# One-core fused attention and FFN kernel: wide gate products, moved bias products, warm-up matmuls, another loop order and bank plan

## The chip, the cores and the metric

The kernel runs on one core of one Trainium2 chip. The metric is device time in microseconds (us) of one execution; lower is better. Times are given as the median of several executions.

## The reference, cut to what matters

The input is 64 sequences of 64 tokens with 128 features, and a context of the same shape. First comes a gated cross attention (4 heads of 32), then six layers of windowed attention (16 heads of 64) and a feed-forward part (FFN). What the change touches:

```
x = layernorm(x);  ig = [x, ctx, ctx] @ Wi + bi;  fg = [x, ctx, ctx] @ Wf + bf     # 8 gate columns in all
cs = cumsum(log_sigmoid(fg));  log_D[s,t] = cs[s] - cs[t] + ig[t], t <= s          # per head
C = (q k^T / sqrt(32)) * exp(log_D - max log_D);  h = C v / (max(|sum C|, exp(-max log_D)) + 1e-6)
x1 = x + headwise_norm(h) * scale                                                 # then six times:
x = attn(shift(x)) + x            # qkv, l2norm(q), l2norm(k), rotary, 64x64 banded softmax per head, Wo
x = (a * gelu(gate)) @ W2 + b2 + x,   [a, gate] = (norm(shift(x)) * g + bln) @ W1 + b1
```

The result is layernorm(x1), put through the six layers, plus x1. The shift b1 + bln @ W1 is called the bias product below; it is one vector per layer.

## The kernel before, in words

**Tiles.** Two sequences make a tile of 128 tokens, two tiles make a pair of 256 tokens. A layer has 16 pairs, six layers have 96 (PAIRS). Every engine has its own program, written out by hand as `step(k, q, L)`: in step k, TensorE (L787) and VectorE (L1543) project and rotate pair k and work on the later stages of pairs k-1 to k-4; ScalarE (L1124) and GpSimd (L452) run the same pipeline with their index one higher. The engines meet only through counting semaphores. An operation that is queued behind a waiting one on its engine waits too. SyncE's queue holds the loads of the next layer's weights and the output.

**PSUM.** There are eight banks: P0, P1, P2, T0, S0, S1 (together `S_`, for scores and probability transposes) and O0, O1 (for values). `UNIT[a][u]` names the bank of projection u (0 to 3 are q and k, 4 and 5 are v) of tile a; `TURN[a][u]` that of the transposes; UPB, WOB, CEB, DNB those of the w1 products, output product, FFN centring and variance, and w2 products. The lists behind each call in the step, such as `(v_evac, k - 1, 4 * k - 1)`, are waits that keep a bank free: v_evac counts copies of v, rope_done rotaries (units 0 to 3 of each tile), te_done copies of transposes, s_sub subtractions of the row maximum, pt_evac copies of the probability transposes, ot_evac copies of the values, resid and ffn_done the two residual additions.

**The stages of a pair.** TensorE projects with three fp32r matmuls per unit (L669 to L671). ScalarE squares q and k (L1012), VectorE sums them (L1406), rotates (two operations, L1416 and L1419) and runs nine small Newton operations (L1421). GpSimd adds (L426) and scales (L435). TensorE transposes (L681), ScalarE copies (L1031), TensorE multiplies the scores (L692, L698), VectorE takes maximum (L1460) and subtracts (L1469), ScalarE exponentiates (L1040), VectorE sums (L1477) and inverts, GpSimd normalises (L444), TensorE transposes (L711), ScalarE copies (L1049), TensorE multiplies values (L729), ScalarE copies (L1060), TensorE multiplies by Wo (L742), VectorE adds (L1498). The FFN follows: centring (L751), square (L1079), variance (L758), logarithm and exponential, scaling (L1506), w1 (L771), GELU (L1106), w2 (L784), residual (L1523). GELU and exponential live in different activation tables; ScalarE loads a table twice a step (L854, L1106).

**Ahead of the loop.** There are eight units of 512 tokens. First the layernorm of x, with a transposed copy of x and of the context and the gates of each unit: `gate_products` (L530) takes 128 columns of x or context as the stationary operand and the 8 gate columns as the moving one. Then `scan_step`s (L1285 to L1303) make cumulative sums and maxima. Then `weight_rows` (L553) and VectorE's `log_weights` (L1306) build log_D in two banks, which are exponentiated (L922), multiplied with the scores (L1327) and used in `mixed_values` (L590, matmuls at L604); the normalised result is added to x, normalised again and transposed (L616). `bias_products` (L543, matmuls at L550) run around the last two of these transposes, and `add_biases` (L1251) after them.

Of the kernel before, what the change touches and what calls it, by code (L numbers as in the profile page):

```python
# [68 lines left out]
def transformer_program(nc, x, ctx_in, wgate, bgate, outnorm, wqkv, qscale, kscale, wo, w1, w2, vec,  # L69
                        rot_c, band_c, causal_c, out):  # L70
    with ExitStack() as stack:
# [6 lines left out]
        def sem(name):  # L78
# [78 lines left out]
        gexp = [arena[:, 8320:9344], arena[:, 9344:10368], flat_es[:, 0:1024]]  # L157
        gpk = arena[:, 10368:10880].rearrange("p (f n) -> p f n", f=4)
        gro = g8(arena[:, 10880:11904])
        band_f = arena[:, 11904:11968]  # L160
        early_v = vt[:].rearrange("p a n -> p (a n)")
        centred = [early_v[:, 0:512], early_v[:, 512:1024]]
        hmix = [early_v[:, 1024:1536], early_v[:, 1536:2048]]
        early_s = sq[:].rearrange("p a n -> p (a n)")
        hsq = [early_s[:, k * 528:(k + 1) * 528].rearrange("p (c n) -> p c n", n=XD + 1) for k in range(2)]
        psq = [early_s[:, k * 528:k * 528 + 512] for k in range(2)]
        x1sq = early_s[:, 1056:1568]
# [4 lines left out]
        a_tok, em_tok, onorm = tiny[:, 0:128], tiny[:, 128:256], tiny[:, 256:384]  # L172
# [8 lines left out]
        w1_all = [flat_es[:, 1024:1706], pT[:, 0, 0:682], pT[:, 1, 0:682]]  # L181
# [15 lines left out]
        xt_mm, ct_mm, xt_kept, ct_kept, gates_mm, gates_kept = map(  # L197
            sem, ("xt_mm", "ct_mm", "xt_kept", "ct_kept", "gates_mm", "gates_kept"))
        c_summed, c_meaned, c_centred = map(sem, ("c_summed", "c_meaned", "c_centred"))

        scan_step, a_mm, a_kept, em_mm, em_kept = map(sem, ("scan_step", "a_mm", "a_kept", "em_mm", "em_kept"))

        rows_mm, g_added, g_exp, scored, weighted, mixed_mm = map(
            sem, ("rows_mm", "g_added", "g_exp", "scored", "weighted", "mixed_mm"))
# [95 lines left out]
        def _(sp):  # L300
# [20 lines left out]
            for layer in range(DEPTH):  # L321
                sp.dma_start(w1_all[layer], w1[layer]).then_inc(ld_bias, 16)
            sp.dma_start(wo_s[:], wo[0]).then_inc(ld_wo, 16)
            sp.dma_start(w1_raw[:], w1[0]).then_inc(ld_w1, 16)
            sp.dma_start(w2_s[:], w2[0]).then_inc(ld_w2, 16)
            with sp.Fori(0, DEPTH - 1) as L:
# [7 lines left out]

                sp.wait_ge(w1_ready, L + 1)
# [12 lines left out]
        def _(pool):  # L348
# [16 lines left out]

            def output_scale(u):
# [5 lines left out]
                gps.tensor_tensor(g3(hmix[u % 2], D), g3(hmix[u % 2], D), mid(onorm[:], 4), ALU.mult).then_inc(h_scaled, 1)  # L372

            def first_residual(u):
# [4 lines left out]
                gps.tensor_tensor(xtok[:, tiles(u)], xtok[:, tiles(u)], hmix[u % 2], ALU.add).then_inc(x1_made, 1)  # L379
# [72 lines left out]
            def step(k, q, L):  # L452
# [10 lines left out]
                scale_qk(k - 2, 1, 2)  # L463
                stationary_lo(k - 1, 1, local(q, 1))
                split_lo_at(q, 2, L, 5)
                rotary_sum(k - 2, 1, 3)
                scale_qk(k - 2, 1, 3)
                rotary_sum(k - 1, 0, 0)
                rotary_sum(k - 1, 0, 1)
                rotary_sum(k - 1, 0, 2)  # L470
                rotary_sum(k - 1, 0, 3)
                rotary_sum(k - 1, 1, 0)
                split_lo_at(q, 1, L, 0)
                normalise(k - 2, 0)
                rotary_sum(k - 1, 1, 1)
                split_lo_at(q, 1, L, 1)
                normalise(k - 2, 1)
# [3 lines left out]
            for u in range(UNITS):  # L481
                centre_values(u)
# [21 lines left out]
        def _(pe):  # L504
# [15 lines left out]

            def norm_transposes(u):
# [3 lines left out]
                for k in range(4):  # L525
                    last = nc.tensor.transpose(TP[u % 2][:, k * 128:(k + 1) * 128], centred[u % 2][:, k * 128:(k + 1) * 128],
# [3 lines left out]
            def gate_products(u):  # L530
# [4 lines left out]
                pe.wait_ge(ct_kept, u + 1)  # L535
# [310 lines left out]
        def _(act):  # L846
# [48 lines left out]
            for u in range(UNITS + 2):  # L895
# [8 lines left out]
                if unit(u - 1):  # L904
                    keep_norm(u - 1)
# [735 lines left out]
```

## Time and profile before

| | us |
|---|---|
| median of 3 executions | 3013.07 (3012.09 to 3014.18) |
| profiled execution | 3015.32 |
| its span, first to last instruction | 3013.5 |
| mean granted TensorE clock in it | 0.984 |

The profile shows one execution. PE is TensorE's matmuls, PEld its weight loads, DVE is VectorE, ACT ScalarE, POOL GpSimd, SP SyncE. L12 is line 12 of the kernel. A row of the timeline gives start, duration, engine, line, operation, the tiles written and read, the shape, how many instructions were merged, and in brackets the idle time before them and what ended it. An fp32 matmul is recorded as two instructions. Matmuls are pipelined, so a recorded one ends later than the next one starts; start to start is what one costs.

### The profile page before, as it was taken

What the parts mean: (1) busy time and instruction counts of PE and PEld (TensorE: products, weight loads), DVE (VectorE), ACT (ScalarE), POOL (GpSimd) and SP (SyncE); (2) the same over time, 40 slices, a digit from 0 to 9 for tenths busy, and PEclk for the clock granted to TensorE, in tenths of its full rate; (3) what the DMA queues carried; (4) which work ended last, traced back from release to release, by engine and by line L of the source; (5) the groups of instructions that cost most, each with busy time, mean ns of one, the idle gap of its engine ahead of it and who ended that gap; (6) DMA issues with size and microseconds to landing.
All of it is one profiled execution on the core that took longest, in us unless ns stands there. A gap on an engine that the chain in (4) does not pass through costs nothing.

```text
span 3013.5 us, 107450 instructions
## 1 busy us (share of the span) xinstructions
PE 2836.8 (94%) x38748; PEld 2298.8 (76%) x38748; DVE 2627.5 (87%) x4740; ACT 2316.3 (77%) x4228; POOL 2347.8 (78%) x2199
## 2 busy tenths in 40 slices
PE   7889999999999999999999999999999999999998
PEld 6767777777777777777777777777777777777776
DVE  5589898998989898988989898898989898988985
ACT  3467878878787878778787878878787887788785
POOL 1588888887888887788887878787788888787883
PEclk9599999999999999999999999999999999999999
DMA  4000000000000000000001000000000000000001
GB/s 134 23 2 2 0 0 0 0 14 26 1 0 0 0 14 25 2 0 0 0 2 37 2 0 0 0 1 14 26 1 0 0 1 14 5 1 0 0 0 29
DMA packets 23086, 28.27 MB, mean 9 GB/s; under 512 B 6480, under 2 KB 19792, under 8 KB 22096
## 3 DMA queue, kind: packets, MB, share of 16 engines
q1 hardware_dynamic: 22864, 25.34, 2.7%
q8 instruction: 136, 2.23, 0.3%
q14 instruction: 86, 0.70, 0.1%
HBM read 23.24 MB, written 2.10 MB: 8 GB/s over the span
## 4 chain that ended last, share of the span: by engine, by line
PE 73%; ACT 12%; issue 9%; DVE 3%; POOL 2%; ACTq 1%; DMA 0%; POOLq 0%; SPq 0%; DVEq 0%
PE o L742 10%; PE s L698 6%; PE s L711 6%; PE p L669 4%; PE p L681 4%; PE o L784 4%; PE o L729 3%; ACT vt L1021 3%; PE p L670 3%; PE p L671 3%; PE o L681 3%; PE s L681 3%; PE p L771 3%; PE o L771 2%; ACT oT L1060 2%
## 5 line engine op out<-in xcount | busy, mean ns | idle before, releaser
L426 POOL TENSOR_TENSOR arena<-arena 128x512 f32<-128x512 f32 x768 | 968.1, 1281 | 27.2 <-POOL xs_lo L415 19.6
L435 POOL TENSOR_TENSOR arena<-arena,rinv 128x512 f32<-128x512 f32 x768 | 778.1, 1044 | 187.5 <-DVE rinv L1445 168.8
L444 POOL TENSOR_TENSOR es<-es,sinv 128x1024 f32<-128x1024 f32 x192 | 365.5, 1903 | 285.7 <-DVE sinv L1486 285.7
L1406 DVE TENSOR_REDUCE ss<-sq 128x8 f32<-128x512 f32 x768 | 504.1, 677 | 1.3 <-ACT sq L1012 1.3
L669 PE MATMUL p<-w_hi,xs_hi 128*128 128x512 f32 x576 | 283.0, 491 | 115.0 <-ACT vt L1021 82.7
L1416 DVE TENSOR_TENSOR arena<-p,tabs 128x512 f32<-128x512 f32 x288 | 197.1, 684 | 198.3 <-ACT sq L1012 198.2
L742 PE MATMUL o<-oT,wo_s 128*128 128x256 f32 x1536 | 347.1, 379 | 0.0
L1012 ACT ACTIVATE sq<-p 128x512 f32<-128x512 f32 x288 | 177.1, 615 | 193.6 <-PE p L671 193.0
L742 PEld LDWEIGHTS o<-oT,wo_s 128*128 128x128 f32 x1536 | 291.3, 190 | 43.2
L1040 ACT ACTIVATE es<-es 128x1024 f32<-128x1024 f32 x192 | 202.5, 1055 | 97.4 <-DVE es L1469 97.2
L1460 DVE TENSOR_REDUCE smax<-s 128x16 f32<-128x1024 f32 x192 | 235.0, 1224 | 9.1 <-PE s L698 8.9
L669 PEld LDWEIGHTS p<-w_hi,xs_hi 128*128 128x128 f32 x576 | 109.4, 190 | 173.4 <-ACT vt L1021 122.5
L1477 DVE TENSOR_REDUCE ssum<-es 128x16 f32<-128x1024 f32 x192 | 233.2, 1215 | 1.1 <-ACT es L1040 1.1
L670 PE MATMUL p<-w_lo,xs_hi 128*128 128x512 f32 x576 | 230.5, 400 | 0.0
L1469 DVE TENSOR_TENSOR es<-s,smax 128x1024 f32<-128x1024 f32 x192 | 230.1, 1199 | 0.0
L698 PEld LDWEIGHTS s<-kT,qT 64*64 64x64 f32 x12288 | 196.6, 134 | 43.5 <-issue 43.5
L671 PE MATMUL p<-w_hi,xs_lo 128*128 128x512 f32 x576 | 229.0, 398 | 0.0
L1049 ACT COPY pT<-s 128x1024 f32<-128x1024 f32 x192 | 194.4, 1012 | 40.1 <-PE s L711 40.1
L729 PE MATMUL o<-pT,vt 64*64 64x64 f32 x12288 | 223.9, 222 | 0.0
L698 PE MATMUL s<-kT,qT 64*64 64x64 f32 x12288 | 223.0, 221 | 0.0
L711 PE MATMUL s<-ident,es 128*128 128x128 f32 x1536 | 204.7, 276 | 5.4 <-POOL es L444 5.3
L1060 ACT COPY oT<-o 128x512 f32<-128x512 f32 x384 | 208.0, 603 | 0.0
(232 smaller groups left out, 7443.1 us busy)
## 6 DMA issues: line engine op xcount, KB each, us to landing
w_raw<-in_wqkv SPq DMA_DIRECT2D x6, 1536.0 KB, 7.2
wo_s<-in_wo SPq DMA_DIRECT2D x6, 512.0 KB, 3.7
out_x<-xtok SPq DMA_DIRECT2D x8, 256.0 KB, 3.0
w_raw<-in_w SPq DMA_DIRECT2D x6, 341.0 KB, 4.0
xtok<-in_x SPq DMA_DIRECT2D x3, 512.0 KB, 7.2
arena<-in_ctx SPq DMA_DIRECT2D x3, 512.0 KB, 7.1
w_s<-in_w SPq DMA_DIRECT2D x6, 192.0 KB, 2.4
oT<-in_w SPq DMA_DIRECT2D x3, 341.0 KB, 6.8
```

Of the source, the lines that this page charges most:

```text
L426: gps.tensor_tensor(ad[:, c, :], cr[:, c, :], ur[:, c, :], ALU.add).then_inc(add_done, 1)
L435: gps.tensor_tensor(g3(ad[:, c, :], DH), g3(ad[:, c, :], DH), bc(rinv[:, 8 * c:8 * c + 8], DH), ALU.mult).then_inc(rv_done, 1)
L444: gps.tensor_tensor(g3(es[:, a, :], S), g3(es[:, a, :], S), bc(sinv[:, a, :], S), ALU.mult).then_inc(pn_ready, 1)
L669: mm(bk[:], xh, wh, start=True, stop=False)
L670: mm(bk[:], xh, wl, start=False, stop=False)
L671: mm(bk[:], xl, wh, start=False, stop=True).then_inc(qkv_mm, 1)
L681: last = nc.tensor.transpose(bk[:, k * 128:(k + 1) * 128], ad[:, 4 * a + u, k * 128:(k + 1) * 128], ident[:])
L698: last = mm(SC[h][HALVES[x], c:c + 64], qT[HALVES[h], a, K, s * 64:s * 64 + 64], kT[HALVES[h], a, K, s * 64:s * 64 + 64], start=False, sto ...
L711: last = nc.tensor.transpose(S_[:, b * 128:(b + 1) * 128], es[:, a, b * 128:(b + 1) * 128], ident[:])
L729: last = mm(OT[s][HALVES[h], K * 64:K * 64 + 64], vt[HALVES[s], a, hd * DH:(hd + 1) * DH], pT[HALVES[s], a, c:c + 64], start=True, stop=True)
L742: last = mm(WOB[:, 0:256], wo_s[:, k, :], oT[:, k, :], start=(k == 0), stop=(k == 7))
L1406: v.tensor_reduce(ss[:, 8 * c:8 * c + 8], g3(sq[:, u, :], DH), AX_X, ALU.add).then_inc(ss_red, 1)
```

## The change

Ahead of the loop: a unit's gates become two products with the 8 gate columns stationary and 512 tokens moving, whose 8 rows ScalarE copies out and TensorE turns back; ScalarE's copy of the transposed context goes to VectorE, VectorE's normalisation to GpSimd; `log_weights` goes, and two products of `gro[:, 3, :]` with chosen columns of the identity do its addition in the bank; ScalarE exponentiates from the banks; bf16 matmuls are added that nothing reads (`warm`). hmix and hsq have one buffer in place of two, and many early buffers lie elsewhere. In the loop: another bank plan and another order on all four engines; the bias products stand in step 1 behind its first projection, `add_biases` at the start of VectorE's step 1. w1 of layer 0 is loaded before the others and serves for its bias product, and `scale_w1(0)` runs in mixing unit 6. A table load of ScalarE's step is left out while no GELU has run.

```diff
-        UNIT = ((P[0], P[1], S0, O1, P[2], P[0]), (O0, T0, P[1], T0, P[1], S1))
-        TURN = ((T0, P[2], O0, S1), (P[1], O1, P[1], S1))
-        UPB = (O0, P[1], P[2])
-        WOB, CEB, DNB = O1, T0, O1
+        UNIT = ((P[2], T0, O1, O0, P[0], P[2]), (P[1], O1, P[1], T0, P[2], S1))
+        TURN = ((O0, P[0], S1, S0), (P[2], T0, O1, T0))
+        UPB = (P[0], S0, P[1])
+        WOB, CEB, DNB = T0, P[1], O0
...
+            def warm(n):
+                for k in range(n):
+                    mm(OT[0], identb[:], identb[:].unsqueeze(1).broadcast_to([128, 4, 128]), start=True, stop=True)
...
-                for k in range(4):
-                    o = SC[u % 2][:, 8 * k:8 * k + 8]
-                    mm(o, xlT[u][:, k * 128:(k + 1) * 128], wg[:, 0, :], start=True, stop=False)
-                    last = mm(o, cT[u][:, k * 128:(k + 1) * 128], wg_kv[:], start=False, stop=True)
+                mm(SC[u % 2][0:8, :], wg[:, 0, :], xlT[u], start=True, stop=False)
+                mm(SC[u % 2][0:8, :], wg_kv[:], cT[u], start=False, stop=True).then_inc(gates_mm, 1)
...
+                for h in range(2):
+                    chosen = ident[:, 64 * h + 8 * u:64 * h + 8 * u + 8].unsqueeze(2).broadcast_to([128, 8, 64])
+                    mm(TP[h][:, :], gro[:, 3, :], chosen, start=False, stop=True, skip_group_check=True)
...
+            pe.wait_ge(small_ready, 1)
+            warm(10)
+            for u in range(UNITS + 3):
                 if unit(u):
                     context_transposes(u)
+                if u == 0:
+                    warm(6)
+                if u == 1:
+                    warm(4)
...
             x1_transposes(UNITS - 2)
-            bias_products(range(4, DEPTH))
+            pe.wait_ge(x1_kept, UNITS - 1)
+            warm(12)
             x1_transposes(UNITS - 1)
```

`warm(4)` also stands ahead of the first transposes of the scan and ahead of `weight_rows(0)`. The new step of TensorE (its bank waits left out):

```
project(k,0,0)  bias_products_at(q, L)  transposes(k-1,0,0)  project(k,0,1)  transposes(k-1,0,1)  project(k,0,2)
transposes(k-1,0,2)  ffn_centre(k-3)  transposes(k-1,0,3)  project(k,0,3)  transposes(k-1,1,0)  ffn_var(k-3)
transposes(k-1,1,1)  scores(k-1,0)  project(k,0,4)  transposes(k-1,1,2)  project(k,0,5)  transposes(k-1,1,3)
ffn_down(k-4)  scores(k-1,1)  project(k,1,0)  out_product(k-2)  project(k,1,1)  prob_transposes(k-1,0)
project(k,1,2)  project(k,1,3)  values(k-1,0)  prob_transposes(k-1,1)  ffn_up(k-3,0)  project(k,1,4)
ffn_up(k-3,1)  values(k-1,1)  project(k,1,5)  ffn_up(k-3,2)
```

Of ScalarE (weight splits left out; x is stationary_hi, sq square_qk, v evacuate_v, t evacuate_t):

```
x(k-1,0) sq(k-2,1,1) evacuate_pt(k-3,0) ffn_input(k-4) sq(k-2,1,2) sq(k-2,1,3) v(k-2,0,0) v(k-2,0,1) evacuate_pt(k-3,1)
evacuate_ot(k-3,0) ffn_gelu(k-5,0) v(k-2,1,0) evacuate_ot(k-3,1) ffn_gelu(k-5,1) ffn_gelu(k-5,2) scale_w1_at exp_ln_tables(k-5)
sq(k-1,0,0) v(k-2,1,1) sq(k-1,0,1) t(k-2,0,0) t(k-2,0,1) sq(k-1,0,2) t(k-2,0,2) ffn_square(k-4) t(k-2,0,3) sq(k-1,0,3)
t(k-2,1,0) t(k-2,1,1) x(k-1,1) ffn_ln(k-4) t(k-2,1,2) ffn_rstd(k-4) t(k-2,1,3) exponent(k-2,0) sq(k-1,1,0) exponent(k-2,1)
```

Of VectorE (r is rotary, ss sum_squares):

```
add_biases_at(q, L) new_tables_at r(k,0,0) ss(k,0,0) r(k,0,1) ss(k,0,1) r(k,0,2) ss(k,0,2) r(k,0,3) row_max(k-1,0) row_shift(k-1,0)
ss(k,0,3) ffn_residual(k-4) new_vectors_at ffn_scale(k-3) row_sum(k-1,0) row_max(k-1,1) row_inverse(k-1,0) row_shift(k-1,1)
r(k,1,0) row_sum(k-1,1) residual(k-2) row_inverse(k-1,1) r(k,1,1) ss(k,1,0) ss(k,1,1) ss(k,1,2) ss(k,1,3) r(k,1,2)
newton_ops(k) ffn_hidden(k-3,0) r(k,1,3) ffn_hidden(k-3,1) ffn_hidden(k-3,2)
```

On GpSimd `stationary_lo(k-1,1)` moves from behind `scale_qk(k-2,1,2)` to behind `rotary_sum(k-1,0,0)`, and each `normalise` goes ahead of one more sum or weight split. SyncE waits for vec_ready as well before it loads the next w1.

## Rows read from the trace of the kernel before

**Rows 1.** The page: busy time, share of the span, instructions.

```profile
PE 2836.8 (94%) x38748; PEld 2298.8 (76%) x38748; DVE 2627.5 (87%) x4740; ACT 2316.3 (77%) x4228; POOL 2347.8 (78%) x2199
```

**Rows 2.** Who waited for whom: us in total, times, longest.

```profile
PE p L669 <- ACT vt L1021: 82.7, 91, 1.8
```

**Rows 3.** Timeline of TensorE, one step in layer 3: start, duration.

```profile
1604.30 0.50 PE L669 MATMUL p<-w_hi,xs_hi 128*128 128x512 f32 x1
...
1606.28 0.50 PE L669 MATMUL p<-w_hi,xs_hi 128*128 128x512 f32 x1 [1.02 <-ACT vt L1021]
...
1611.91 0.39 PE L692 MATMUL s<-band,twin 64*128 64x512 bf16 x2
...
1613.32 0.70 PE L758 MATMUL t<-fsq,ones 128*128 128x256 f32 x2
...
1616.13 1.46 PE L784 MATMUL o<-fh,w_s 128*128 128x256 f32 x6
...
1621.76 3.62 PE L742 MATMUL o<-oT,wo_s 128*128 128x256 f32 x16
1625.21 1.04 PE L711 MATMUL s<-ident,es 128*128 128x128 f32 x8
1626.08 1.03 PE L771 MATMUL p<-fxn,w_s 128*128 128x256 f32 x4
...
1633.41 0.50 PE L669 MATMUL p<-w_hi,xs_hi 128*128 128x512 f32 x1
```

**Rows 4.** Timeline of TensorE: the first projection.

```profile
150.10 0.77 PE L669 MATMUL p<-w_hi,xs_hi 128*128 128x512 f32 x1 [4.80 <-POOL xs_lo L415]
```

**Rows 5.** Timeline of TensorE: start of the last full step.

```profile
2928.77 0.49 PE L669 MATMUL p<-w_hi,xs_hi 128*128 128x512 f32 x1
```

**Rows 6.** Timeline of ScalarE around the same step.

```profile
1603.72 1.28 ACT L854 ACT_TABLE_LOAD   x1
...
1629.98 1.01 ACT L1049 COPY pT<-s 128x1024 f32<-128x1024 f32 x1 [0.35 <-PE s L711]
1630.89 1.08 ACT L1060 COPY oT<-o 128x512 f32<-128x512 f32 x2
1631.85 0.62 ACT L1021 COPY vt<-p 128x512 f32<-128x512 f32 x1
```

**Rows 7.** Timeline of VectorE in the same step.

```profile
1613.46 1.22 DVE L1460 TENSOR_REDUCE smax<-s 128x16 f32<-128x1024 f32 x1
1614.60 0.68 DVE L1406 TENSOR_REDUCE ss<-sq 128x8 f32<-128x512 f32 x1
```

**Rows 8.** Timeline of GpSimd in the same step: seven scalings.

```profile
1603.35 7.06 POOL L435 TENSOR_TENSOR arena<-arena,rinv 128x512 f32<-128x512 f32 x7 [1.82 <-DVE rinv L1445]
```

**Rows 9.** Timeline of TensorE: the first projection of layer 3.

```profile
1545.84 0.63 PE L669 MATMUL p<-w_hi,xs_hi 128*128 128x512 f32 x1 [4.12 <-issue]
```

**Rows 10.** Timeline of TensorE: context transposes of two gate units in succession.

```profile
19.28 1.09 PE L518 MATMUL p<-ident,arena 128*128 128x128 f32 x4
...
24.56 1.09 PE L518 MATMUL p<-ident,arena 128*128 128x128 f32 x4
```

**Rows 11.** The chain of waits: mixed values of two units (start, us).

```profile
116.82 3.64 PE o L604 x64
...
125.46 3.63 PE o L604 x64
```

**Rows 12.** Timeline of TensorE: mixed values at the full clock.

```profile
68.26 2.06 PE L604 MATMUL o<-arena 64*64 64x33 f32 x64
```

**Rows 13.** Windows: length, busy PE PEld DVE ACT POOL, PEclk, DMA share, GB/s.

```profile
80.00:90.00 10.00, 8.70 (x230) 7.48 (x216) 6.30 (x16) 5.37 (x16) 5.98 (x6) 0.50 0.01 2
```

**Rows 14.** The chain of waits: part of the bias products.

```profile
139.99 4.35 PE p L550 x24
```

**Rows 15.** Timeline of VectorE: step 0, first rotary and last Newton operation.

```profile
152.49 0.69 DVE L1416 TENSOR_TENSOR arena<-p,tabs 128x512 f32<-128x512 f32 x1 [7.45 <-ACT sq L1012]
...
167.74 0.23 DVE L1445 SCALAR_TENSOR_TENSOR rinv<-nwt 128x64 f32<-128x64 f32 x1
```

More of the change, by code:

```diff
@@ L627, in _ @@
                     gate_products(u - 2)
+                if unit(u - 3):
+                    gate_transposes(u - 3)
+            pe.wait_ge(gates_kept, 2 * UNITS)
+            warm(4)
             pe.wait_ge(scan_step, 4)
@@ L920, in weights_exp @@
                     return
-                act.wait_ge(g_added, u + 1)
-                fn(gexp[u % 3], gexp[u % 3], ACT.Exp).then_inc(g_exp, 1)
+                act.wait_ge(rows_mm, u + 1)
+                since(act, mixed_mm, u - 2)
+                for k in range(2):
+                    last = fn(gexp[u % 3][:, k * 512:(k + 1) * 512], TP[k][:], ACT.Exp)
+                last.then_inc(g_exp, 1)
+                if u == 0:
+                    act.wait_ge(em_mm, 1)
+                    fn(em_tok, OT[0][:, 0:128], ACT.Exp).then_inc(em_kept, 1)
             def mixed_square(u):
@@ L928, in mixed_square @@
                 act.wait_ge(h_sized, u + 1)
-                since(act, h_summed, u - 1)
+                since(act, h_summed, u)
                 for k in range(2):
-                    last = fn(hsq[u % 2][:, 8 * k:8 * k + 8, 0:XD], g3(OT[k][:, 0:264], 33)[:, :, 0:XD], ACT.Square)
+                    last = fn(hsq[:, 8 * k:8 * k + 8, 0:XD], g3(OT[k][:, 0:264], 33)[:, :, 0:XD], ACT.Square)
                 last.then_inc(h_squared, 1)
@@ L1211, in _ @@
             tt(twin[:, 64:128], ident[:, 0:64], ident[:, 64:128], ALU.add)
-            tt(centring[:], ident[:], ones[:], ALU.subtract)
+            tt(centring[:], ident[:], ones[:], ALU.subtract).then_inc(small_ready, 1)
             def x_sum_of(u):
@@ L1303, in _ @@
             ts(gro[:, 5, :], gro[:, 4, :], -1.0, None, ALU.mult).then_inc(scan_step, 1)
-            def log_weights(u):
-                if not unit(u):
-                    return
-                dve.wait_ge(rows_mm, u + 1)
-                if u == 0:
-                    dve.wait_ge(a_kept, 1)
-                since(dve, mixed_mm, u - 2)
-                for k in range(2):
-                    a = heads(a_tok, u)[:, k, :]
-                    last = tt(g3(gexp[u % 3][:, k * 512:(k + 1) * 512], S), g3(TP[k][:], S), bc(a, S), ALU.add)
-                last.then_inc(g_added, 1)
             def weighted_scores(u):
@@ L1394, in _ @@
                        ALU.mult).then_inc(tabs_ready, 1)
-                    v.tensor_copy(ss[:, 0:1], ones[:, 0:1]).then_inc(small_ready, 1)
-            add_biases()
             def sum_squares(p, a, u):
```

306 lines of the change are left out of this document (161 added, 145 removed).

## The prediction

> **What bounds the kernel now.** I read the busy shares first, then who waits for whom, then the timelines of one step. TensorE is busy for 94% of the span, VectorE for 87%, GpSimd for 78%, ScalarE for 77% [rows 1]: nearly, not wholly, a TensorE-bound loop. Its one repeated idle stretch ends with ScalarE's copy of v out of a bank: 91 waits, 82.7 us [rows 2]. A step lasts 1633.41 - 1604.30 = 29.11 us [rows 3]. Its first two projections start 1.98 apart [rows 3], where one that follows another directly needs three matmuls at 0.235, 0.70; the mean wait of 0.91 [rows 2], to which 0.17 of a last matmul's tail is to be added, says 1.1. So TensorE's own work is about 28.0 a step. The rest of the span: 150.1 before the first projection [rows 4], and 3013.5 - 2928.8 = 84.7 from the start of the last full step, drain and output included [rows 1, 5].
>
> **The loop's new order, walked round once.** The arithmetic in steps 5 to 15 of a layer is unchanged, so only waits can go. TensorE's blocks, start to start in rows 3: projection 0.70 after a projection, 0.79 elsewhere; four transposes 0.35; band plus scores 1.41; w2 products 1.30; output product 3.45; probability transposes 0.87; w1 products 0.68 (four instructions of 0.215 less overlap, as in the 16 of the output product), values 1.10 with 0.10 for the carried wait. End to end in the new order they give about 27.5, since the scores no longer follow a w1 product. That is the lower end.
>
> Then I looked for a circle of waits that takes longer. Time 0 is the start of the second tile's scores.
> 1. TensorE: scores 1.41, projection 0.80, output product 3.45, projection 0.79, probability transposes 0.87, two projections 0.70 and 0.88, values 1.10, second probability transposes to their end 1.09: 11.1 [rows 3].
> 2. ScalarE: probability copy 0.91, first oT copy 0.96, table load 1.28, GELU 0.37, v copy 0.47, second oT copy 0.96, two GELUs 0.9, table load 1.28: the first square starts 7.2 later, at 18.3 [rows 6]. Before the change only one of the two loads stood between these transposes and the copy that TensorE waited for.
> 3. ScalarE goes on with seven operations at 0.47, and the FFN's square takes 0.39: done at 22.1 [rows 6].
> 4. TensorE's variance product waits for it: 0.54, transposes and their turn 0.53, scores 1.41, projection 0.79, transposes 0.35, projection 0.79, transposes 0.4, w2 products 1.30, and the second scores again: 6.1 to 6.2 more, 28.3 [rows 3].
>
> VectorE closes a second circle: from the end of the first square at 19.0 three rotaries (1.2, two operations of 0.60 each), two sums of squares (0.60), the fourth rotary, row maximum 1.14 and subtraction 1.22 reach the second scores at 28.1 [rows 7]. Its branch to the values of tile 0, which now wait for the rotary of unit (1,1) because both use bank O1, comes at 8.95 where TensorE wants 8.9: a tie. GpSimd has eight scalings (1.01 apart), eight sums (1.25), two normalisations (1.9) and the xs_lo pairs, 24 us a step, and 0.4 us to spare at its nearest due time [rows 8]. So I take 28.35 a step in place of 29.1, 0.75 less. A new layer's first step waits 4.12 us for 'issue' [rows 9], behind no engine's work; this stays. Six weight splits (1.27 each) enter GpSimd's queue there, which now has less slack: I charge 1 us a layer. Twelve steps of the first layer give 9, eighty later ones 60 - 5 = 55: **64 us less**. Bounds: 27.5 a step (142 less) and 29.1 (nothing).
>
> **Gates.** Eight matmuls a unit, 0.43 us apart because each loads 128 columns for 8 that pass, become two of 512 columns; a unit takes 24.56 - 19.28 = 5.28 [rows 10]. No row shows an fp32 product 512 wide. The 256-wide ones are two instructions 0.215 apart at the full clock (3.45 for 16) [rows 3], so 512 costs 0.86; at half clock 1.6 to 1.7, by the same mixed values at both, 3.64 and 2.06 [rows 11, 12]. Two: 1.7 or 3.4. With transposes (2.0 cold) and the turning back of the gate rows (0.5) a unit takes 5.9 cold; warm, TensorE needs 2.9 and VectorE becomes the bound, with five 0.6 us operations, the context copy among them, and two small ones: 4.0. Eight units: from 10 less to 5 more. I take 7 less, nearer to warm, since ten warm-up products run before data come. The normalisation on GpSimd adds 1.0 once to the latency; the centring of values is queued behind it and nobody needs that yet.
>
> **Mixing units.** VectorE's 1.2 us of adding log weights go; TensorE gets two 512-wide fp32 products instead. A unit's period is 125.46 - 116.82 = 8.64: mixed values 3.64, then small hops and the weighted scores, 5.0 [rows 11]. With the mixed values at 2.06 and less on VectorE it is 6.9: seven periods, 12 less. Cold, TensorE's queue alone is 3.6 + 1.0 + 1.1 + 2.4 + 3.4 = 11.5: 20 more. The granted clock was 0.50 here (1.2 GHz) though TensorE was 87% busy by the rows [rows 13]; the wide products fill the array where 33-column ones did not. I take 7 less. Single in place of double hmix and hsq wait for operations of a period earlier.
>
> **Bias products.** 24 instructions take 4.35 us [rows 14], so all 72 take 13. Without them the last unit's own chain ends the preamble: the seventh unit's transposes no longer hold up the eighth's square, which starts 2.4 earlier; the 12 warm-ups (0.43 each cold) are done near 143; scaling w1 (0.86) and one table load leave the path. Together 5 less. In step 1 they stand behind the first projection, and VectorE's first rotary is queued behind add_biases. TensorE gets there about 13 us after VectorE began step 0 (rotary (1,0) ends at 8.4; then three squares, three v copies and two projections); VectorE is done with step 0 at 167.97 - 152.49 = 15.5 [rows 15] plus a rotary of 1.2. At 13 us the bias ends at 26, 9 late; at half of that, 3 late. Such products ran at half clock, so I take 8 more. SyncE loads w1 earlier and one bias copy less: no cost, as both land during the preamble. Skipped table loads in the first steps give 1 us.
>
> **Sum.** -64 (loop) - 7 (gates) - 7 (mixing) - 5 (end of preamble) + 8 (bias) - 1 = -76. The profiled execution took 3015.3, 2.2 above the median of 3013.07: 2939 for it, 2937 for the median.
>
> **Rivals.** A measurement can tell about 0.2% (6 us) from no change.
> - *The circle is longer than I walked it (slower than before).* Place: the values of tile 0, waiting for the rotary (1,1) behind exponent, row sum and residual, all ties within 0.1 us. A tie that falls late is paid in every step. All gain is gone when a step takes 29.2; at 29.7 the time is 3013 - 12 + 5 + 55 = 3061. For: one more table load on the path, no slack above 0.5. Against: every duration is from steady rows. Chance 0.11.
> - *A table switch costs more than its load.* Two loads are on the circle. With 1.38 us more behind each, a step would be 28.35 + 2.76 = 31.1 and the time 3013 - 7 + 92 x 2.0 = 3190. The row shows the load itself at 1.28 [rows 6], and the next operation started 0.02 after it. Chance 0.01. The Trainium skill (ScalarE: Activation LUTs, What ACT_TABLE_LOAD costs) gives 1283 ns and a drain of 1380 on top; by that this rival holds, and the trace agrees with the first figure only.
> - *TensorE alone bounds the loop.* If ScalarE's copies come earlier than I queue them, 27.5 to 27.9 a step: 2860 to 2896. Chance 0.13.
> - *The warming does not take.* Gates +5, mixing +20, bias +9, the loop as forecast: 2937 + 12 + 27 + 1 = 2977. Chance 0.10.
> - *The waits only move.* VectorE's circle or GpSimd's splits take back most, 28.75 to 29.1 a step: 2975 to 3006. Chance 0.10.
> - Forecast, 28.1 to 28.7 a step, 2914 to 2969: 0.55.
>
> The range goes from 2885 to 2995; it leaves out the slow rival and half of the TensorE-bound one. Faster by over 0.2%: 0.86; within: 0.03; slower: 0.11.
>
> **What would show it.** Right: steps 28.1 to 28.7 apart; the wait on the v copy gone from the list of waits, with less than 0.7 on the FFN's square, the subtraction or the rotary in its place; a granted clock near 1 between 60 and 130 us; the first projection near 131; a gap ahead of step 1's first rotary. Wrong: steps above 29; 512-wide products at 1.7 us throughout; or a layer's 4.1 us changed, which I hold to be untouched.

## The result, and the profile after

The changed kernel takes **2998.52 us** (median of 6, 2992.42 to 3003.74), the kernel before 3014.51 in the same comparison: ratio 0.9946, 95% interval 0.9933 to 0.9959. So it is faster, by 16 us, where 76 were forecast, and outside the range. The profiled execution took 2995.7, its span is 2993.9, 19.6 less than before. Cut into four parts (each time is the start of a projection in TensorE's timeline):

| part | before | after | difference | forecast |
|---|---|---|---|---|
| up to the first projection | 150.1 | 138.5 | -11.6 | -19 |
| first two steps | 45.4 | 58.9 | +13.5 | +8 |
| the other 93, to the start of the last full step | 2733.3 | 2707.3 | -26.0 | -64 |
| from there to the end | 84.7 | 89.3 | +4.6 | 0 |

(The skipped table loads, forecast at -1, are in no row.) The table rests on one execution each. The first projection stands at 138.5 here, but in the profiled executions of the five experiments below that keep this preamble at 138.8, 141.3, 141.5, 141.5 and 141.9, so 9 to 10 less than before is nearer the mark than 11.6.

The page after, first its busy line, which answers to [rows 1]:

```profile
PE 2868.5 (96%) x38755; PEld 2278.3 (76%) x38755; DVE 2694.7 (90%) x4723; ACT 2280.7 (76%) x4230; POOL 2362.9 (79%) x2207
```

The list of waits: the projection's wait on the copy of v [rows 2] is gone. Others, each in nearly every step, have taken its place:

```profile
PEld s L729 <- DVE es L1498: 31.4, 89, 1.0
PEld p L795 <- ACT fsq L1122: 22.6, 89, 0.9
PE s L718 <- ACT vt L1064: 19.2, 74, 1.0
PEld o L718 <- POOL arena L443: 23.8, 85, 1.6
```

L729 are the scores, L795 the variance, L718 the transposes. The last one holds up weight loads only: the matmuls on its two sides start 0.23 apart, as elsewhere. Half of the circle that the prediction walked, on TensorE's timeline, from one second scores (1693.96) to the next (1722.68):

```profile
1693.96 0.39 PE L729 MATMUL s<-band,twin 64*128 64x512 bf16 x2
...
1704.05 1.09 PE L748 MATMUL s<-ident,es 128*128 128x128 f32 x8
...
1713.77 0.65 PE L718 MATMUL s<-ident,arena 128*128 128x128 f32 x4 [0.20 <-ACT vt L1064]
...
1716.43 0.70 PE L795 MATMUL p<-fsq,ones 128*128 128x256 f32 x2
...
1722.68 0.39 PE L729 MATMUL s<-band,twin 64*128 64x512 bf16 x2
```

and ScalarE's part between the second probability transposes (L748) and the variance:

```profile
1705.26 1.06 ACT L1092 COPY pT<-s 128x1024 f32<-128x1024 f32 x1
...
1711.27 1.28 ACT L893 ACT_TABLE_LOAD   x1
1712.57 0.60 ACT L1055 ACTIVATE sq<-p 128x512 f32<-128x512 f32 x1
...
1715.91 0.47 ACT L1122 ACTIVATE fsq<-p 128x256 f32<-128x256 f32 x1
```

A step takes 1722.68 - 1693.96 = 28.72 in place of 29.11. The circle closes as it was walked, each link a little longer: 11.18 to the end of the transposes, 0.12 + 7.31 to the first square (1712.57), 3.81 to the end of the FFN's square, 6.30 from there to the second scores (0.05 of it until the variance product starts). VectorE's branch ties with it: from the end of the first square its rotaries, sums, maximum and subtraction (1721.19 + 1.23) end 0.26 ahead of the second scores.

```profile
1713.29 0.69 DVE L1445 TENSOR_TENSOR arena<-p,tabs 128x512 f32<-128x512 f32 x1 [1.12 <-ACT sq L1055]
...
1721.19 1.23 DVE L1498 TENSOR_TENSOR es<-s,smax 128x1024 f32<-128x1024 f32 x1
```

Not every step is steady. Layers are counted from 0 here, as in the rows of before. By the starts of TensorE's first projections, the next to last step of layers 1 to 4 (the expectations below call it the last) takes 32.0, 30.5, 31.9 and 32.0 where it took 29.1. ScalarE's timeline shows why: the first fence is a steady step, the second the one in which ScalarE, which works one step ahead in its own program, leaves its inner loop.

```profile
1930.42 0.60 ACT L1055 ACTIVATE sq<-o 128x512 f32<-128x512 f32 x1 [0.50 <-PE o L708]
1931.28 1.02 ACT L1092 COPY pT<-s 128x1024 f32<-128x1024 f32 x1 [0.26 <-PE s L748]
```

```profile
1957.10 1.06 ACT L1083 ACTIVATE es<-es 128x1024 f32<-128x1024 f32 x1 [1.51 <-DVE es L1498]
1960.01 0.30 ACT L1045 CAST xs_hi<-xT 64x128 fp32r<-64x128 f32 x1 [1.85 <-PE o L708]
...
1960.63 0.60 ACT L1055 ACTIVATE sq<-o 128x512 f32<-128x512 f32 x1
1961.92 1.01 ACT L1092 COPY pT<-s 128x1024 f32<-128x1024 f32 x1 [0.69 <-issue]
```

The profile puts the 1.85 down to a matmul that had long been done (in another layer the same gap reads 2.09 <-issue), and the copy is late by a further 0.69. Each lies on the circle now. Before the change the stall was there too, hidden by an idle time of 1.89 that ScalarE has a little later in a steady step; its row of before in the same step:

```profile
1972.78 0.30 ACT L1002 CAST xs_hi<-xT 64x128 fp32r<-64x128 f32 x1 [2.61 <-PE p L671]
```

TensorE waits 1.7 to 1.9 for the late copy in all of these steps; that alone makes 30.5. In the three steps of 31.9 to 32.0 the granted clock then falls to the lower of its two levels as well, and what follows takes twice as long. Second probability transposes in such a step (1.09 in the steady one above), then four us behind them in such a step and in that of 30.5 (columns as in [rows 13]):

```profile
1964.26 1.76 PE L748 MATMUL s<-ident,es 128*128 128x128 f32 x8
```

```profile
1965.00:1969.00 4.00, 4.00 (x15) 3.41 (x14) 3.86 (x9) 3.77 (x6) 1.86 (x3) 0.63 0.00 0
1498.00:1502.00 4.00, 3.94 (x55) 3.12 (x57) 3.90 (x8) 3.98 (x7) 1.59 (x2) 1.00 0.00 0
```

So of about 3.2 us that such a step is too long, some 1.4 is the clock.

On the other hand TensorE's own stall at a layer's start, [rows 9], is smaller:

```profile
2004.35 0.50 PE L706 MATMUL p<-w_hi,xs_hi 128*128 128x512 f32 x1 [2.08 <-issue]
```

Last, step 1. The bias products stand here, at half clock after the first 12, and VectorE waits for them:

```profile
157.17 1.25 PE L577 MATMUL o<-vecs_all,w_raw 128*128 128x1 f32 x12
158.29 4.17 PE L577 MATMUL o<-vecs_all,pT 128*128 128x1 f32 x24
162.32 6.98 PE L577 MATMUL o<-vecs_all,oT 128*128 128x1 f32 x36
```

```profile
169.33 0.17 DVE L1304 TENSOR_TENSOR vecs_all<-o,vecs_all 128x12 f32<-128x12 f32 x1 [10.44 <-PE o L577]
```

### The profile page after: what moved, and what is told of

It is laid out like the page before. It is cut to its first block, busy times and chain, and to the rows that moved or that the text cites. A ratio compares the mean times of both kernels' runs of the same rounds, so it can differ in the third digit from the quotient of the medians.

```text
span 2993.9 us, 107607 instructions
## 1 busy us (share of the span) xinstructions
PE 2868.5 (96%) x38755; PEld 2278.3 (76%) x38755; DVE 2694.7 (90%) x4723; ACT 2280.7 (76%) x4230; POOL 2362.9 (79%) x2207
## 4 chain that ended last, share of the span: by engine, by line
PE 84%; issue 5%; ACT 4%; DVE 4%; POOL 2%; ACTq 0%; POOLq 0%; DVEq 0%
PE t L779 10%; PE s L735 6%; PE o L766 6%; PE s L748 5%; PE p L808 5%; PE p L706 5%; PE p L707 4%; PE p L708 4%; PE o L821 4%; PE s L718 3%; PE o L718 3%; PE t L718 3%; PE s L808 3%; PE p L795 2%; PE s L729 2%
## 5 line engine op out<-in xcount | busy, mean ns | idle before, releaser
L779 PE MATMUL t<-oT,wo_s 128*128 128x256 f32 x1536 | 347.1, 379 | 0.0
L779 PEld LDWEIGHTS t<-oT,wo_s 128*128 128x128 f32 x1536 | 291.3, 190 | 43.2
L706 PE MATMUL p<-w_hi,xs_hi 128*128 128x512 f32 x576 | 299.2, 519 | 19.1 <-issue 11.4
L1055 ACT ACTIVATE sq<-o 128x512 f32<-128x512 f32 x288 | 187.4, 651 | 47.1 <-PE o L708 46.3
L1092 ACT COPY pT<-s 128x1024 f32<-128x1024 f32 x192 | 198.7, 1035 | 28.3 <-PE s L748 25.8
L808 PE MATMUL p<-fxn,w_s 128*128 128x256 f32 (+1 forms) x768 | 206.5, 392 | 5.5 <-ACT vt L1064 4.4
```

The source lines that it names most:

```text
L706: mm(bk[:], xh, wh, start=True, stop=False)
L779: last = mm(WOB[:, 0:256], wo_s[:, k, :], oT[:, k, :], start=(k == 0), stop=(k == 7))
L808: last = mm(UPB[c][0:FCH[c], (1 - gate) * 256:(2 - gate) * 256], w1_s[:, o:o + FCH[c]], fxn[:], start=True, stop=True)
L1055: fn(sq[:, u, :], UNIT[a][u][:], ACT.Square).then_inc(sq_done, 1)
```

## The experiments

All ratios below are against the kernel before, measured on the same chip. Differences in us are between medians, some of them from different chips, on which the kernel before took 3013.5 to 3015.7.

### What bounds a step

**tables_out**:

```diff
-    fn(fh[rows, c, :], UPB[c][rows, 0:256], ACT.Gelu, ...)
+    fn(fh[rows, c, :], UPB[c][rows, 0:256], ACT.Square, ...)
...
-                exp_ln_tables(k - 5)
```

> The GELU is replaced by the square of its argument, which needs no other activation table, and the table load at the end of the GELUs is left out, so the loop has no table loads. It leaves the GELU out of the computation. Theory (a circle: from the second tile's scores through TensorE to the probability transposes, through ScalarE with both table loads to the first square, and from there by two branches back to the scores, each 10.2 us): both loads lie on the part that the branches share, so the circle falls by 2.56 and TensorE alone is left: 27.6 to 28.0 us a step in place of 28.73, in all about 2915 us. Rival A (TensorE's own work with its small excesses is what takes 28.73): the step stays at 28.6 to 28.75. Rival B (VectorE's own operations in their order bound the step, whatever ScalarE does): also 28.6 to 28.75, with VectorE waiting for almost nothing.

2930.66 us (0.9719, 0.970 to 0.974). A step takes 28.04:

```profile
1715.51 0.39 PE L729 MATMUL s<-band,twin 64*128 64x512 bf16 x2
...
1743.55 0.39 PE L729 MATMUL s<-band,twin 64*128 64x512 bf16 x2
```

The square takes what the GELU took (0.477 and 0.479 on average), so only the loads differ. The list has no wait of a matmul left that TensorE meets in every step and that other engines end; the weight loads' wait on GpSimd stays (24.4 us, 89 times) and delays no matmul. So the loads are on the circle, rivals A and B fall, and 28.04 is TensorE's own work in this order: my 27.5 was half a microsecond too low, and 28.0 was what I had worked out for the order before. By that estimate the new order saves TensorE nothing. Only 0.69 of the two loads' 2.56 could be gained before TensorE bounds the step, so this run alone can't tell one load on the circle from two; that both are is read from ScalarE's rows.

**rotary_short**:

```diff
+                if a == 0 and u < 2:
+                    last.then_inc(rope_done, 1)
+                    return
                 swapped = bk[:]...
```

> VectorE leaves out the second operation (the sine part) of the first two rotaries of tile 0, 0.60 us each, so its branch from the first square to the second scores is 1.2 us shorter; part of the rotary is left out of the computation. Theory (two branches behind one shared part, tied): ScalarE's branch with the FFN's square and the variance still takes 10.2 us, so the step stays at 28.65 to 28.75. Rival (VectorE alone bounds): 27.5 to 27.9. The time follows: 2995 by the theory, about 2905 by the rival.

2997.91 us (0.9943, 0.992 to 0.996), steady step 28.73 to the hundredth. VectorE's branch alone is not the bound. No run shortens ScalarE's branch alone.

**branches_short** (as the run before, and on ScalarE):

```diff
                 evacuate_t(k - 2, 0, 1)
+                ffn_square(k - 4)
                 square_qk(k - 1, 0, 2)
                 evacuate_t(k - 2, 0, 2)
-                ffn_square(k - 4)
```

> As the run before, and ScalarE does the FFN's square two operations earlier, which shortens its branch by 0.9 to 1.0 us as well. Theory: both branches are now shorter, the circle would take 27.7, and the step falls to 27.7 to 28.1 (TensorE's own work, or what is left of the circle), about 2925 us in all. Rival A (the step is TensorE's own work at 28.73): no change, 28.6 to 28.75. Rival B (VectorE's operations alone): that was already to be seen in the run before, and this one adds nothing to it.

2978.18 us (0.9877, 0.986 to 0.990), step 28.46. Less than the 0.6 to 1.0 a step expected: there is a third branch. Both waits ahead of L729 and L795 are gone, the one at the third transposes is not:

```profile
1730.61 0.65 PE L718 MATMUL s<-ident,arena 128*128 128x128 f32 x4 [0.20 <-ACT vt L1064]
```

They need bank S1, whose v ScalarE copies right behind the second table load and the first square. From the second probability transposes to these TensorE takes 1730.61 - 1720.89 = 9.72, without table loads 1734.97 - 1725.61 = 9.36. So the step splits up: 28.04 of TensorE's own work, about 0.4 lost ahead of the third transposes, 0.27 ahead of the variance; together 28.7. Ahead of the second scores nothing is lost that TensorE's timeline shows: they start 1.39 behind the w2 products both in the change and without table loads.

**branches_real** has ScalarE's edit too, and in place of the shorter rotaries a sum is put off:

```diff
                 rotary(k, 0, 2)
-                sum_squares(k, 0, 2)
                 rotary(k, 0, 3)
                 row_max(k - 1, 0)
                 row_shift(k - 1, 0)
+                sum_squares(k, 0, 2)
```

> Nothing is left out: ScalarE does the FFN's square two operations earlier and VectorE the sum of squares of unit (0,2) behind the row maximum and subtraction of tile 0, so both branches are shorter, by 1.0 and 0.6. Theory (28.05 of TensorE's own work, 0.41 lost ahead of the third transposes behind ScalarE's second table load, 0.27 lost to the two branches ahead of the variance and the second scores): only the 0.27 goes, the step is 28.46, some 80 steps give 20 us: 2974 to 2980. Rival (what VectorE and ScalarE put off comes late elsewhere, the transposes' copies or the second tile's subtraction): 28.6 to 28.9.

2985.91 us (0.9905, 0.989 to 0.992), step 28.50: 12.6 us less than the change, where 20 were expected. The steady steps give about 0.23 each, some 18 to 20 in all; the fourth step of layers 1 to 5 is 30.5 to 30.6 in place of 29.5 and takes 5 back, which I didn't follow up. The list also has a new small wait, of the values on VectorE's rotary (16.5 us, 77 times): the tie that the first rival had named.

### What the ends of the layers cost

**exit_moved**: the last three calls of ScalarE's step become `step_tail`, and the loop runs over a tail and the next step's head, so that its exit falls ahead of the square that waits anyway.

```diff
-                with act.Fori(6, NQUAD) as q:
-                    step(NQUAD * L + q, q, L)
+                with act.Fori(6, NQUAD) as q:
+                    step_tail(first + q - 1, q - 1, L)
+                    step(first + q, q, L)
```

> The same operations in the same order on every engine; only the place at which ScalarE leaves its inner loop of a layer moves, from behind the second exponential (ScalarE then starts its next operation 1.9 to 2.1 us late and a later one 0.6 to 0.7 late, both ended by issue) to ahead of the square that it waits 1.67 us for anyway. Theory (ScalarE's late start at the loop's exit lies on the circle now): the last step of a layer falls from 32.0 to 29.5 to 30.2, in all 6 to 11 us less, 2988 to 2992. Rival A (the weight splits make the last step long): 32.0 stays. Rival B (the stall follows the exit and costs the same in its new place): 31.5 to 32.5 in the last or the next to last step.

2985.74 us (0.9907, 0.989 to 0.992): 12.8 less than the change. The steps in question take 28.7 to 28.8, not even the 29.5 expected; the gaps of the two ScalarE fences above are gone. In their place, at the exit:

```profile
1977.66 1.06 ACT L1083 ACTIVATE es<-es 128x1024 f32<-128x1024 f32 x1 [0.38 <-DVE es L1508]
1980.39 0.60 ACT L1055 ACTIVATE sq<-p 128x512 f32<-128x512 f32 x1 [1.67 <-PE p L708]
```

1.67 is the idle time of a steady step here (it was so before the edit too), so the exit is covered. The weight splits (rival A) are innocent. About 4 of the 12.8 us are the lower clock in three of the steps, which no longer comes.

### What the preamble's changes are worth

**loop_alone** is the kernel before with the new orders and banks of the step (and without the table loads in the first steps); gates, mixing and bias products stay as they were.

> The kernel before with only the new orders of the step on four engines and the new bank plan; gates, mixing and bias products stay ahead of the loop as they were. Theory (the loop gives about 21 us and the changes ahead of it and in step 1 give nothing together, 11.6 less before the first projection and 13.5 more in the first two steps): first projection at 150, first two steps 16 and 29.3, steady step 28.73, 2992 to 2996 us. Rival (the preamble's part is a true gain of 10 and the loop gives the rest): 3002 to 3006.

2988.56 us (0.9904, 0.989 to 0.992), **10 us faster than the whole change**. First projection at 148.4, first two steps 47.9, the rest 2700.7. So the changes ahead of the loop and in step 1 cost time in sum. The two profiled executions differ by only 5.0 (2988.9 and 2993.9 of span): the preamble gives 9.9, the bias products take 11.0 back, the rest takes 6.6, and the end is 2.6 shorter. Nearly all of the 6.6 is in the steps of ScalarE's loop exit, 30.1 each here and 30.5 to 32.0 there, with the same ScalarE step: the pT copy's extra issue gap doesn't occur (0.4 a step), nor does the lower clock behind it (1.4 in three steps). Whether a wait is followed by the lower clock differs from one profile to the next: bias_spread has it in one such step, bias_mix in two. I take the missing gap for a matter of where the loop's instructions come to lie; only the next two runs test that, on TensorE.

**no_warm** leaves out all `warm` calls, **thin_warm** keeps them with one column each:

```diff
-    mm(OT[0], identb[:], identb[:].unsqueeze(1).broadcast_to([128, 4, 128]), start=True, stop=True)
+    mm(OT[0][:, 0:1], identb[:], identb[:, 0:1], start=True, stop=True)
```

> All warm-up matmuls are left out. Theory (the 20 ahead of and among the first transposes are what lifts the granted clock, the wide products alone do not): the clock is 0.50 for much of the preamble, gate units take 5.3 to 5.9 in place of 4.6 and mixing units 8.6 or more in place of 7.1, first projection at 155 to 170, 3010 to 3025 in all. Rival (the wide products keep TensorE at the full clock by themselves): first projection at 134 to 140, the same time as the changed kernel or 2 us less.

> Each of the 40 warm-up matmuls moves one column in place of 512: as many instructions in the same places, but next to no work. Theory (without the warm-ups the kernel was 13 us slower not because of the clock, but because 40 instructions fewer shift the rest of TensorE's program, so that a fetch stall of 2.3 us stands in each layer's second projection product too): first projection at 137 to 141, no such stall, the step behind a layer's first one 29.4 as in the changed kernel, 2994 to 3002 in all. Rival (the warming did it): 3008 to 3014, as without the warm-ups.

no_warm took 3011.36 us (0.9988, 0.998 to 1.000), thin_warm 2999.49 (0.9951, 0.994 to 0.997). By time my expectation for no_warm came true, by its mechanism not: its first projection stood at 140.7, within the 138.5 to 141.9 of the six profiled executions with the change's preamble. Its clock was 0.83 and 0.67 from 40 to 50 and from 50 to 60 us, and full or nearly so (0.99, then 1.00) from 60 to 110, without any warm-up. With the warm-ups it was 1.00 from 40 to 60 in two of the six, and 0.83 in the other four, which are those with the first projection at 141.3 to 141.9. The window of the mixing units, which answers to [rows 13]:

```profile
80.00:90.00 10.00, 9.22 (x220) 5.99 (x219) 6.45 (x18) 5.59 (x18) 7.65 (x8) 1.00 0.01 3
```

What it lost stands at the start of layers 2 to 5, in TensorE's timeline, where the second product of a projection stalls too:

```profile
2012.02 0.49 PE L696 MATMUL p<-w_hi,xs_hi 128*128 128x512 f32 x1 [2.13 <-issue]
2014.53 0.59 PE L697 MATMUL p<-w_lo,xs_hi 128*128 128x512 f32 x1 [2.01 <-issue]
```

Four such stalls, 9.2 us by the list of waits; behind them matmuls run at half clock for a while, and the four steps are 11.5 longer in all. With 40 thin matmuls in the same places they are gone and the time is that of the change. So no worth of the warm-up matmuls as warmth can be measured, and they are worth 12 us as 40 instructions that happen to shift the rest. The expectations call it a fetch stall; what makes it isn't shown.

### Where the bias products could stand

**bias_mix** puts one layer's 12 products ahead of each of the mixed values 2 to 7 and drops the last 12 warm-ups:

```diff
                 weight_rows(i + 2)
+                if i >= 2:
+                    pe.wait_ge(h_normed, i)
+                    pe.wait_ge(h_squared, i)
+                    bias_products(i - 2)
                 mixed_values(i)
```

> The bias products leave step 1: one layer's 12 stand ahead of the mixed values of each of the mixing units 2 to 7, where TensorE waits for VectorE's weighted scores, and add_biases stands at the end of the preamble; the 12 warm-ups at its end are left out. Theory (bias products in step 1 cost what they last, 11 to 12 us): step 1 falls from 41.0 to 29.3 to 30, the mixing units take no longer, first projection 136 to 139, in all 2982 to 2987. Rival A (TensorE has no room in the mixing units: 12 x 0.09 to 0.18 us a unit are added): first projection 143 to 150, 2990 to 2997. Rival B (step 1 is long for another reason): it stays above 35.

2992.86 us (0.9929, 0.991 to 0.995), step 1 29.7, first projection 148.0: rival A. TensorE's timeline shows two mixing units:

```profile
92.27 1.35 PE L574 MATMUL o<-vecs_all,pT 128*128 128x1 f32 x12
93.56 2.06 PE L631 MATMUL o<-arena,vt 64*64 64x33 f32 x64
...
102.29 2.06 PE L631 MATMUL o<-arena,vt 64*64 64x33 f32 x64
```

The period is 8.73 with the products and 7.3 without: they are paid in full. A mixing unit is now bound by a chain that lies mostly on TensorE (90% busy from 80 to 90 us in the change), with its two wide products, rows and values, and about 0.5 of waiting for ScalarE's copy, not by VectorE as I had assumed.

**bias_spread** uses the idle stretches instead: 36 products behind the last mixed values, 12 in place of the warm-ups, 12 behind the last transposes, 12 in step 0, in bank S0.

```diff
+            for layer in range(3):
+                bias_products(layer)
             x1_transposes(UNITS - 2)
-            pe.wait_ge(x1_kept, UNITS - 1)
-            warm(12)
+            bias_products(3)
             x1_transposes(UNITS - 1)
+            bias_products(4)
```

> The 72 bias products are spread over places where TensorE is idle in the changed kernel: 36 behind the last mixed values (6.3 us idle), 12 in place of the 12 warm-ups, 12 between the last transposes and the first projection (2.5 idle), 12 in step 0 (2.3 idle). VectorE adds them at the start of step 1. Theory (they cost 12 us in step 1 because the rotaries and the transposes stood behind them, and nothing where TensorE is idle): first projection 136 to 139, step 1 at 29 to 30.5, 2984 to 2989 in all. Rival (something else delays the first projection, as when they stood in the mixing units): first projection 142 to 148, 2991 to 2996.

2986.39 us (0.9911, 0.990 to 0.993): 12.1 less than the change, step 1 at 30.0, first projection at 140.0. In step 1 they had cost nearly what they last: the first two steps fall from 58.9 to 47.9.

### Together

**best** is bias_spread, exit_moved and branches_real in one.

> The three edits together: bias products spread, ScalarE's loop exit moved, both branches shortened. Theory (they act in different places: 12 us in step 1, 13 at the ends of the layers, 13 in the steps): 2998 - 36 to 38 = 2960 to 2963. Rival (the gains overlap, or the changed lengths of the programs bring fetch stalls back): 2968 to 2985.

**2960.82 us (0.9826, 0.981 to 0.984)**, 37.7 less than the change, where the three gave 12.1, 12.8 and 12.6 alone. The gains add up since they act in different places. Its first projection is at 139.96; in the last two mixing units the clock has fallen, as it has there in the change itself (3.62 and 3.63 for the same two rows):

```profile
104.85 2.02 PE L631 MATMUL o<-arena,sq 64*64 64x33 f32 x64
...
111.88 3.63 PE L631 MATMUL o<-arena,vt 64*64 64x33 f32 x64 [3.47 <-DVE vt L1371]
...
120.51 3.62 PE L631 MATMUL o<-arena,vt 64*64 64x33 f32 x64 [2.74 <-DVE vt L1371]
```

**tail_warm** adds to it:

```diff
                 mixing_scores(i + 1)
+                if i in (5, 6):
+                    pe.wait_ge(g_exp, UNITS)
+                    for k in range(10):
+                        mm(TP[1][:, :], identb[:], identb[:].unsqueeze(1).broadcast_to([128, 4, 128]), start=True, stop=True)
```

> The kernel with the three edits, and 10 matmuls of 512 columns, which nothing reads, ahead of the mixed values of each of the last two mixing units, where TensorE is idle for 3.47 and 2.74 us; the last wide products end at 105 and the clock falls at about 111. Theory (the last two units are slow, 8.6 in place of 7.3, because the clock has fallen): both mixed values take 2.06 in place of 3.62, both units about 7.1, the transposes and bias products after them are faster too, first projection 4 to 5 us after where it would be less, so at 135 to 136.5 in place of 139.96, in all 2956 to 2958. Rival A (the warm-ups outlast the idle time and hold up the mixed values): 139 to 141. Rival B (the clock falls nonetheless): mixed values at 3.6 and no change. Rival C (20 instructions more shift TensorE's program and bring another fetch stall into every layer): 10 us more.

2960.49 us (0.9818, 0.981 to 0.983), the same time. Both mixed values did take the full clock's duration, but the second ten warm-ups ran at half clock and held the values up:

```profile
105.22 2.02 PE L631 MATMUL o<-arena,sq 64*64 64x33 f32 x64
...
108.71 2.33 PE L684 MATMUL p<-identb 128*128 128x512 bf16 x10
112.25 2.13 PE L631 MATMUL o<-arena,vt 64*64 64x33 f32 x64 [1.21 <-DVE vt L1375]
...
116.83 4.34 PE L684 MATMUL p<-identb 128*128 128x512 bf16 x10
121.10 2.06 PE L631 MATMUL o<-arena,vt 64*64 64x33 f32 x64
```

From the mixed values of unit 5 to the first projection it is 33.6 us in place of 35.1. Theory and rival A each hold in part, and 1.5 us can't be told in the total.

## Why the prediction was wrong

**The loop (-64; it gave -26).** The circle was the right one: the table loads are on it (tables_out for the loads, the rows for both of them), VectorE's branch closes within 0.3 of ScalarE's (the rows; rotary_short alone gains nothing), the wait on the v copy went. The forecast of 28.35 a step failed by its size. Each link was walked with the shortest duration of a steady row and no hop between engines: 11.1, 7.2, 3.8 and 6.2, where the rows give 11.18, 7.43, 3.81 and 6.30. So the circle was 28.3 and is 28.7; 0.38 over 93 steps is 35 of the 38 us that are missing here. VectorE's circle was told with two sums of squares where the order has three; as listed its items end at 27.4 and not at 28.1, with the third at 28.0. The lower end was wrong as well: TensorE's own work is 28.04, not 27.5, so what could be gained at all was 1.07 a step, not 1.6. The blocks as I listed them add up to 26.8 to 27.0 with 0.54 each for centring and variance, so that 27.5 doesn't follow from them; they lack what a block costs more behind one of another kind (a projection 0.89 behind the output product, not 0.79). And a branch was missing, that of the third transposes.

By time the case that came true was "the waits only move", 2975 to 3006, to which I gave 0.10 since I took each tie for a hit. By its mechanism it is only half right: it named VectorE's circle and GpSimd's splits, and a step of 28.75 at least, where ScalarE's branches and loop exits took the gain. Nor does the step explain the time by itself: with 28.73 in my sum the forecast would have been 2972. The other 26 us are the terms that follow, some 22, and 5 by which the two profiled executions lie apart from the medians (2.2 above it before, 2.8 below it after).

**The ends of the layers (+5; about +8).** The term named the wrong engine. I held a layer's 4.12 at the start [rows 9] to be untouched and asked only what TensorE waits for. It fell to 2.1 to 2.5 (which by itself I had called a sign of being wrong), and ScalarE's stall at its loop exit, which had been there unseen behind slack, came onto the circle: 12.8 us by exit_moved, the lower clock behind it included. The four steps cost 10.0 more than before; the fourth step of layers 1 to 5 gives a part back (29.5 for 30.7), so that the net miss of this term is only some 3 us. The question to ask had been whose loop exits and issue gaps lie on the new circle.

**Bias products (+8; 11 to 12).** Place and mechanism as forecast, a gap of 10.44 on VectorE ahead of the rotary. They took 12.1 (forecast 13), but began at 157.17, 16.3 behind VectorE's start of step 0 (140.88) and not 13, when VectorE was nearly done with it (157.61 + 1.2). The first two steps are 13.5 longer than before; 2.5 of it is the new order's, since loop_alone has 47.9 for 45.4, and 11.0 the bias products'. bias_spread wins 12.1 back: "3 to 9 late" ended too low.

**Gates (-7; -5.4).** Weight rows begin at 53.98 in place of 59.36. The wide product took 0.86 as estimated (20.84 to 21.70), the unit 4.62 rather than 4.0. GpSimd's normalisation, which I had priced at a latency of 1.0, is a likely cause: VectorE's centring takes 1.59 in place of 0.68 when GpSimd works beside it (below), and VectorE is idle for 0.4 of a unit only. No run moves the normalisation back.

**Mixing (-7; -2).** The units themselves gave 5.6 (mixed values 0 to 7 take 51.6, before 57.2), but the first mixed values came only 1.85 earlier though the weight rows began 5.4 earlier, as two sets of wide products now stand ahead of them. I had let VectorE bound a unit; bias_mix shows that TensorE has no room in it. I had also taken the 8.64 of one period for all seven, where before they average 8.17 (7.3 to 8.6, by the clock).

**Warming (0.10 for "does not take").** It took until some time between 100 and 110 us, and not by the warm-ups: with none at all the clock was full from 60 to 110 us. I had asked for a clock near 1 up to 130; it was 0.50 from 110 to 130, and the last two sets of mixed values took 3.62 and 3.63 as before. That wide products are what keeps the clock up, the reason that I gave second, fits but isn't shown: no run takes them out alone, and loop_alone, which has the old preamble, differs in more than that. Warm-ups and wide products should have been costed apart.

**End of preamble (-5; -4.2)**: right. The 12 warm-ups there delay the last transposes by 1.8 (ready at 133.63, started at 135.42). **The drain** I had costed at nothing; it is 4.6 longer. It belongs to the new order of the loop, since loop_alone with the old preamble has it too (7.2 longer). I put it down to the w2 products and the output product that stand ahead of the w1 products in its chain; no run shows that.

The Trainium skill (ScalarE: Activation LUTs, What ACT_TABLE_LOAD costs) had given the rival of 31.1 a step. The rows after show the square 0.02 behind the end of the load (1711.27 + 1.28 and 1712.57) and a step of 28.7: the measurement agrees with the first figure and not with the second.

## What to carry to other kernels

When a change makes a circle of waits nearly as long as the busiest engine's own work, walk it with measured start-to-start times that include the hop between engines (0.05 to 0.26 us each here), sum the busiest engine's work from rows as the true floor, and count a tie as a loss. Ask for every engine on the new circle what it does at loop exits and layer starts: a stall that was hidden in slack is paid in full once its engine is on the path, and it can be moved to where the engine waits anyway. One-off work goes where the engine idles for others, never ahead of the queue that feeds them; and before a gain is put down to what instructions do (warming here), try as many that do nothing.

## What the runs showed of the hardware

**The number of instructions can matter by itself.** Forty matmuls fewer ahead of the loop brought a 2.0 to 2.5 us stall into each of four layer starts; forty that do nothing took it away. Such stalls read "<-issue", or name an instruction that was long done.

**A wait can cost twice.** TensorE waited 1.7 to 1.9 us in each of four steps; in three of them the granted clock was then at its lower level for part of the next few us, and the step was 1.4 longer than the fourth, in which it stayed at 1.00.

**VectorE beside GpSimd.** In the changed preamble, VectorE's centring, with two inputs in SBUF, took 1.59 while GpSimd worked, and 0.68 when it had just finished (its operation before the first row ended at 20.63):

```profile
21.11 0.68 DVE L1274 TENSOR_TENSOR sq<-xtok,fh 128x512 f32<-128x512 f32 x1
...
29.45 1.59 DVE L1274 TENSOR_TENSOR sq<-xtok,fh 128x512 f32<-128x512 f32 x1 [0.41 <-ACT fh L903]
```

```profile
29.45 1.05 POOL L366 TENSOR_TENSOR arena<-arena,fh 128x512 f32<-128x512 f32 x1
```

1.05 plus 0.6 is about 1.6: it looks as if VectorE's operation ran after GpSimd's, not beside it. The Trainium skill (SBUF — State Buffer, Terms) says that the two engines share one pair of ports and that the one without it is blocked for the whole instruction; by that rule, the trace agrees.

**The granted clock** stayed at 1.00 through the mixing units as long as their two 512-column fp32 products ran (the last start at 100.42), was 0.88 from 100 to 110, and 0.50 behind that, with TensorE's rows 73% busy and the mixed values of the last two units still to come:

```profile
110.00:120.00 10.00, 7.26 (x163) 6.71 (x161) 5.23 (x14) 4.05 (x13) 5.93 (x6) 0.50 0.24 99
```
